# A bias added to the residual rows in a transformer block: by VectorE instructions, or by an adding DMA a group

## The edit

VectorE's `add_y_bias` goes away. ScalarE lays the 64 bias values out once as 32 copies a partition (`y_bias_rows`, 128 x 2,048). GpSimd then issues one DMA a group, after its own work of step 2, that reads these rows and adds them to the group's x in SBUF. VectorE's `add_y` waits for that DMA, with one semaphore for even and one for odd groups.

```diff
+        y_bias_rows = sb("y_bias_rows", ROW)
...
@@ -389,10 +391,22 @@
                 for group, j in ln_at("rstd", n):
                     rstd(PIECES * group + j, j)
 
+            def add_y_bias(g):
+
+                if g == 0:
+                    pool.wait_ge(y_rows_made, 1)
+                pool.wait_ge(ln_centred, PIECES * (g + 1))
+                if g >= 2:
+                    pool.wait_ge(y_added, COUNT["Y", g - 2, 1])
+                nc.gpsimd.dma_start(x[:, g * ROW:(g + 1) * ROW], y_bias_rows[:, :], accum_op=ALU.add)\
+                  .then_inc(y_biased[g % 2], 16)
+
             norm(-1)
             for n in range(PAIRS):
                 shift_pair(n)
                 norm(n)
+                if n % STEPS == 2:
+                    add_y_bias(n // STEPS)
 
             for s in range(S - 2):
                 if s + 4 < S:
@@ -510,16 +524,9 @@
                 dve.wait_ge(ln_mean, MEANS + max(s - 3, 0))
                 row_sum(x[:, s * PIECE:(s + 1) * PIECE], s % PIECES)
 
-            def add_y_bias(g, half):
-
-                dve.wait_ge(ln_centred, PIECES * (g + 1))
-                dst = x[:, g * ROW + half * 2 * PIECE:][:, 0:2 * PIECE].rearrange("q (a f) -> q a f", f=C)
-                nc.vector.tensor_tensor(dst, dst, y_bias[:, :].unsqueeze(1).to_broadcast([P, 2 * WIN, C]),
-                                        ALU.add).then_inc(y_biased, 1)
-
             def add_y(of, w):
                 dve.wait_ge(work_ready["Y"], COUNT["Y", of, w])
-                dve.wait_ge(y_biased, 2 * (of + 1))
+                dve.wait_ge(y_biased[of % 2], 16 * (of // 2 + 1))
                 rows = x[:, of * ROW:(of + 1) * ROW]
                 if w == 0:
                     dst = rows.rearrange("q (p c) -> q p c", p=2)[:, :, SHIFT * C:SHIFT * C + PIECE]
@@ -555,8 +562,6 @@
                     if kind == "Y":
                         add_y(of, i)
                 norm(n)
-                if n < PAIRS and n % STEPS in (3, 5):
-                    add_y_bias(n // STEPS, (n % STEPS - 3) // 2)
             for kind, of, i in tasks_at(PAIRS + TAIL - 0.5):
                 add_y(of, i)
 
@@ -631,6 +636,10 @@
 
             for kind, of, i in tasks_at(-1):
                 take(kind, of, i)
+            act.wait_ge(y_bias_made, 1)
+            nc.scalar.activation(y_bias_rows[:, :].rearrange("q (a f) -> q a f", f=C),
+                                 y_bias[:, :].unsqueeze(1).to_broadcast([P, SIDE, C]), ACT.Copy)\
+              .then_inc(y_rows_made, 1)
             squares_of(-1)
 
             def exp(n):
```

## What the kernel has to compute

```python
h = jnp.roll(_ln(x, ln1_g, ln1_b), (-s, -s), axis=(1, 2))
win = _window_partition(h, w)
qkv = win @ qkv_w + qkv_b
...
attn = jnp.einsum('bnhd,bmhd->bhnm', q, k) * hd ** (-0.5)
attn = jax.nn.softmax(attn + bias + mask, axis=-1)
out = jnp.einsum('bhnm,bmhd->bnhd', attn, v).reshape(nB, N, C)
out = out @ proj_w + proj_b
out = jnp.roll(_window_reverse(out, w, B, H, W), (s, s), axis=(1, 2))
x = x + out
h2 = _ln(x, ln2_g, ln2_b)
h2 = jax.nn.gelu(h2 @ fc1_w + fc1_b) @ fc2_w + fc2_b
return x + h2
```

## The kernel as it stood

| | |
|---|---|
| time, median of 3 runs | 516.2 us (513.24 to 516.45) |
| profiled execution, span | 516.1 us |
| busy: PE, DVE, ACT, POOL | 462.7, 388.9, 359.0, 384.4 us |
| chain that ended last, by engine | PE 53%, DVE 17%, POOL 16%, ACT 8% |
| L517, bias to x on DVE, of the chain | 3% |
| L517, 16 instructions of 128x1024 | 1212 / 1370 / 2974 ns (shortest, median, longest) |
| L643, a copy of 128x1024 on ACT | 1023 ns on average |
| L367, a shift of 128x1024 on POOL | 1937 ns on average |
| DMAs issued by GpSimd | none |

### Profiler output for the unedited kernel

How to read it: one execution, slowest core, us unless ns; L and a number is a source line. 1 busy time by engine, 2 the same in 40 slices (tenths; PEclk the granted TensorE clock), 3 DMA queues, 4 the chain that set the end, 5 groups by cost and what they waited for, 6 DMA issues and landing times.

```text
span 516.1 us, 21507 instructions
## 1 busy us (share of the span) xinstructions
PE 462.7 (90%) x9630; PEld 352.7 (68%) x9630; DVE 388.9 (75%) x549; ACT 359.0 (70%) x501; POOL 384.4 (74%) x376
## 2 busy tenths in 40 slices
PE   0765799999899999999999999998799999999995
PEld 0533587787788788778788778677566666666664
DVE  2865688899779899879899899894467767666752
ACT  0236488878878878778778778775577777777761
POOL 2648959879969979969969978942288888888830
PEclk9998799999999999999999999999999999999999
DMA  8201424411411411411011011000003303311333
GB/s 162 60 1 31 99 47 96 114 34 25 104 38 30 104 39 28 102 34 37 23 29 40 23 25 41 24 23 3 3 3 84 84 12 74 84 46 40 83 83 83
DMA packets 9986, 27.04 MB, mean 52 GB/s; under 512 B 3368, under 2 KB 3368, under 8 KB 7976
## 3 DMA queue, kind: packets, MB, share of 16 engines
q1 hardware_dynamic: 9896, 25.68, 21.1%
HBM read 9.15 MB, written 8.39 MB: 34 GB/s over the span
## 4 chain that ended last, share of the span: by engine, by line
PE 53%; DVE 17%; POOL 16%; ACT 8%; issue 2%; DMA 2%; SPq 0%; ACTq 0%; DVEq 0%
PE work L693 20%; PE outs L693 10%; POOL probs L367 9%; PE trans L693 8%; PE scores L693 6%; DVE negmax L482 5%; DVE probs L476 4%; POOL stat_rstd L333 4%; PE scores L829 3%; PE trans L789 3%; DVE x L517 3%; DMA params<-in_params 2%; POOL xn L344 2%; DVE x L533 2%; ACT qT L605 2%
## 5 line engine op out<-in xcount | busy, mean ns | idle before, releaser
L367 POOL TENSOR_TENSOR probs<-probs,negmax 128x1024 f32<-128x1024 f32 x64 | 123.9, 1937 | 38.4 <-DVE negmax L482 38.4
L333 POOL TENSOR_TENSOR stat_rstd<-stat_var,minus_half 128x8 f32<-128x8 f32 (+1 forms) x62 | 105.0, 1693 | 5.0
L476 DVE TENSOR_TENSOR probs<-scores,bias 128x1024 f32<-128x1024 f32 x64 | 77.9, 1218 | 32.9 <-PE scores L693 32.9
L638 ACT ACTIVATE probs<-probs 128x1024 f32<-128x1024 f32 x64 | 67.7, 1058 | 50.3 <-POOL probs L367 49.8
L338 POOL TENSOR_TENSOR xn<-x,stat_mean 128x256 f32<-128x256 f32 (+1 forms) x91 | 77.2, 867 | 4.1
L482 DVE TENSOR_REDUCE negmax<-probs 128x16 f32<-128x1024 f32 x64 | 78.1, 1220 | 2.2
L693 PEld LDWEIGHTS work<-params,probs 128*64 128x64 f32 x2048 | 62.2, 138 | 23.5 <-DVE x L570 20.5
L693 PE MATMUL scores<-kX,qT 32*64 32x128 f32 x2048 | 71.5, 276 | 7.2 <-DVE probs L476 4.6
L693 PE MATMUL outs<-vX,probsT 128*64 128x34 f32 x2048 | 72.9, 226 | 5.1 <-ACT probsT L643 4.1
L693 PEld LDWEIGHTS outs<-vX,probsT 128*64 128x64 f32 x2048 | 66.0, 139 | 16.4 <-issue 9.5
L789 PEld LDWEIGHTS trans<-ident,probs 128*128 128x128 f32 x512 | 56.2, 142 | 26.4 <-issue 14.2
(11 more groups left out here) (64 smaller groups left out, 691.7 us busy)
## 6 DMA issues: line engine op xcount, KB each, us to landing
kX<-kT SPq DMA_DIRECT2D x124, 64.0 KB, 2.0
x<-in_x SPq DMA_DIRECT2D x32, 224.0 KB
out<-x SPq DMA_DIRECT2D x28, 224.0 KB
x<-in_x SPq DMA_DIRECT2D x32, 32.0 KB
out<-x SPq DMA_DIRECT2D x28, 32.0 KB
out<-x SPq DMA_DIRECT2D x16, 56.0 KB
params<-in_params SPq DMA_DIRECT2D x1, 741.5 KB, 12.3
out<-x SPq DMA_DIRECT2D x16, 8.0 KB
```

Source lines behind the costliest of these rows:

```text
L333: nc.gpsimd.tensor_tensor(stat_rstd[:, cols], stat_var[:, cols], minus_half[:, cols], ALU.pow).then_inc(ln_rstd, pieces)
L367: nc.gpsimd.tensor_tensor(e, e, top, ALU.add).then_inc(shifted, 1)
L476: nc.vector.tensor_tensor(e[:, :].rearrange("q (u a m) -> q a u m", u=2, a=2), scores[:, :].rearrange("q (a u m) -> q a u m", a=2, u=2), b ...
L638: nc.scalar.activation(probs[n % 4][:, :], probs[n % 4][:, :], ACT.Exp)\
```

## Forecast, written ahead of the run

TensorE was taken as almost the limit. Six middle groups at -0.8 us, first and last at -2 each, start-up +2: about -6.8, and 2 back for the transfer: 516.2 - 4.8 = 511.4 us, 8 times in 10 between 504 and 521.

## Timing with the edit

Slower: a run takes 2.2% more time than it did.

The kernel with the adding DMAs took 526.95 us (median of 4, 526.02 to 529.31) against 516.07 us for the kernel before on the same chip: ratio 1.022, 95% interval 1.018 to 1.0259. It is slower by about 11 us. Where an execution has both on record, its measured time is about 2 us more than the span of its profile. All times here compare executions in which TensorE's granted clock was at its usual mean (0.93 to 0.99); one execution of experiment 6, at a mean of 0.57, took 747 us, and is left out.

The account below looks back on a forecast made before the run.

Parts of the forecast that it names:

- A group can give back at most 1.5 us: Main loop: TensorE busy 37.6 of 39.1 us, so a group gains about 1.5 us at most, whatever VectorE loses.
- The issue of 1 to 1.5 us eats only the 1.1 us that the drawn-out shift gets back: End of step 2: GpSimd's DMA issue cancels its shift's 1.1 us; about 1 us remains where VectorE set the pace.
- six groups gain 0.8 us each: Six middle groups of the main loop: -0.8 us each.
- The first and the last group gain 2 us each: First and last group, where TensorE is less full: -2 us each.
- The rows' copy costs 2 us of start-up: Start-up: ScalarE's copy of the rows, twice 1.02 us, just before the squares VectorE waits for: +2 us.
- 2 us for the transfer beside the loads: New bias transfer running beside the loads of x and of the keys: 2 us given back in all.
- the way to a slower time: Keys landing late behind the bias transfer, given as an alternative to a 3 us issue: gain gone, about 8 us added, 522 us.
- The slower outcome by an issue of 3 us: Between steps 2 and 3: GpSimd's issue, held up by VectorE, takes 3 us eight times; about 8 us added, 522 us.

Follow-up runs that it names:

- experiment 6: Kernel before without any bias add, plus ScalarE's copy of the bias rows, which nothing reads; ratio 0.9994 (0.9971 to 1.0018) to the kernel before.

## Afterwards

### Why the prediction was wrong

It was forecast that the adding DMAs would make the kernel slightly faster, 511.4 us; it took 526.95, above the range of 504 to 521.

**The main cause.** The change removed work that other engines nearly hid, and put two new things where nothing hid them. First, eight 1 MB bias transfers inside SBUF, issued in step 2 of each group, run beside the load of x that four groups issue in the same step, and in front of the key copies of step 3. The load draws the bias transfer out, from 7.2 to 9.3 us without a load to about 12 us beside one, and the key copies, which move beside its last part, land in 4.3 to 6.0 us where they took 1.9 to 3.7 in the same groups before. TensorE waits for them: 4.6 us between 90 and 350 us, where it was 0.2. With the loads of x moved to step 6, and nothing else changed, the kernel took 521.7 us in place of 526.95; with the transfers cut to 32 KB it took 521.6. Groups with a load shrank from about 41.0 us to 39.6 in both. Second, GpSimd's issue stood on GpSimd's own chain of steps 0 to 3. The 32 KB transfers issued in step 2 gave groups of 39.6 us and 521.6 us; the same ones issued in step 5 gave 39.1 us and 516.57, level with the kernel before.

The profiles of the changed kernel (523.8 us) and of one with no bias add at all (511.4 us) add up:

| from | to | no add | after | difference |
|---|---|---|---|---|
| start | first step-3 shift | 56.38 | 58.14 | +1.76 |
| first step-3 shift | second | 37.01 | 38.30 | +1.29 |
| second | last, six groups | 234.37 | 243.44 | +9.07 |
| last step-3 shift | end | 183.64 | 183.92 | +0.28 |

The first 1.76 us go with the rows' copy of 1.91 us and the first issue, but the start varies by as much: the kernel before, without the copy, reached this shift at 58.2, with parameters that took 12.3 us to land in place of 11.3. The 1.29 us go with TensorE's clock in that stretch, as said below. Of the 9.07 us, four groups with a load of x took 164.2 us where without the collision they take 4 x 39.6 = 158.4, which is 5.8 us; the other 3.3 us are six times 0.55 for the issue in its place. Against these 12.4 us stands what VectorE's adds had cost: with them left out and nothing in their place the kernel took 513.54 us against 516.71, 3.2 us. That gives 9.2 us slower; measured were 10.9, with an interval of 9.3 to 13.4 (0.018 and 0.0259 of 516). The profiled execution of the changed kernel was the fastest of four, 0.9 us under their median, which makes up half of what is lacking.

**Point by point.**

- *A group can give back at most 1.5 us, because TensorE is nearly full.* Right, and still too generous as a guide. Without any add the middle groups took 39.0 to 39.1 us against 39.4 on average before: 0.3 us. The chain had put 3% of the span, 15 us, on the add. That was not what its removal gave. A group then still held 37.5 us of TensorE's work, and in the one looked at the chain ran through TensorE and its hand-overs to ScalarE (keys, queries) for about 28 of the 39 us.
- *The issue of 1 to 1.5 us eats only the 1.1 us that the drawn-out shift gets back, so six groups gain 0.8 us each.* This is the step that failed first. The issue took 0.92 us, less than assumed, and the shift did get shorter, from 2.96 to 1.95 us behind the issue. But the shift's recovery belongs to the removal, whose whole worth is 0.3 us a group on average, and the issue's 0.55 us come on top of it: the groups without a load went from 39.1 and 39.4 to 39.6 and 39.7 us. Net +0.4 us each where -0.8 was forecast.
- *The first and the last group gain 2 us each.* The first went from 38.7 to 38.3 us between its step-3 shift and the next, and the loop's end behind the last such shift from 17.5 to 17.2 us: 0.4 and 0.3. Without any add the first stretch takes 37.0. There the granted clock was 1.00; it was 0.92 in the kernel before and 0.96 in the changed kernel, and 0.96 as well, with 38.2 to 38.3 us, with the loads moved and with 32 KB transfers in step 2 or step 5. So this 1.3 us goes with the clock and not with the place or the bytes of the DMAs; why the clock fell in all but one of these traces isn't shown.
- *The rows' copy costs 2 us of start-up.* About right: the copy takes 1.91 us, and VectorE's wait behind it is up from 2.40 to 4.20 us. The kernel without adds went from 0.9962 to 0.9994 of the time before when the copy was put in, 1.7 us, with intervals that overlap; by the traces the start-up is 0.8 to 1.8 us longer with the copy.
- *2 us for the transfer beside the loads.* The mechanism was right and was named as the way to a slower time; the size, for which no row stood, was not. It measured 5.8 us. What was missed is the order of events in the step: load of x, bias transfer and key copies all start within 8 us (215.8, 218.7, 223.3 in one group), and the keys are wanted less than 4 us after their last issue (with the loads moved, these scores begin 10.5 us behind the start of the shift, which here would be 229.9; the last copy was issued at 226.29).
- *The slower outcome by an issue of 3 us.* Not so: 0.91 to 1.05 us in every profile. The sum given with it was short as well: 8 us on top of 516.2 are 524 us, not 522. Its other half, keys that land late behind the bias, is what happened.

The keys wait for the bias transfer itself, not behind the load of x in SyncE's own queue: in the group shown that queue moved nothing but the key copies from 225.2 us on, and the last two of them, issued at 225.25 and 226.29, still took 4.3 and 5.2 us. With the full transfers issued in step 5, 0.5 us ahead of a key copy and away from the loads, the kernel took 558.4 us, so the bias transfer is able to do it alone.

Still open: what TensorE's pauses in the middle of a series of matmuls were, 1.0 us in one group of the changed kernel, 2.7 and 2.1 us in two groups with the issue in step 5. The profile names nothing that they waited for. The program's own instructions come by DMA as well (0.03 MB in that stretch of the changed kernel) and may have been late too; no run tells.

### What to carry to other kernels

An instruction that the chain names is worth only the distance to the next limit: leave it out altogether once, with nothing in its place, before paying for a replacement. A large DMA that replaces compute is not free because its own landing is not waited for; look up which small transfers with a waiting consumer start within its landing time, and place it so that these are ahead of it, or far behind (no run here found such a place for the full transfer). And put the issue where its engine waits anyway: the same issue cost 0.55 us a group in one step and about nothing three steps later.

### What was not expected of the hardware

- GpSimd's issue takes the same time for 32 KB as for 1 MB over 128 partitions: 0.92 us in both.
- The adding transfer of 1 MB inside SBUF lands 7.2 to 9.3 us after its issue with the loads moved away, and in 11.7 to 12.2 beside a load. The Trainium skill (DMA: Bandwidth & Descriptors, Bandwidth) gives 6.15 us for 1 MB from HBM, counted without the issue; no plain transfer of that kind was run here.
- A 32 KB adding transfer landed in 2.3 us (median, issued in step 5) and in 5.9 to 6.4 us in the four groups where step 2 had issued a load of x ahead of it (2.2 to 3.9 in the last three groups): here a small transfer on GpSimd's queue was also held up by a large one on SyncE's.
- Moving one issue by three steps changed the time from 527 to 558 us, and a part of that is TensorE's clock: 0.88 to 0.92 granted over six of seven groups, with 32 scores at 1.73 us in place of 1.10, after waits of 3 to 4 us.
